# Merging the local layers into the one block: semaphores cleared during the state space's norm, first layer's inputs copied by halves

## The chip, the cores and the metric

The kernel runs on all 8 cores of one Trainium2 chip. Each core computes one batch entry of 512 tokens by 128 features, and the cores exchange nothing. The time is that of the slowest core, in device microseconds; a kernel's time is the median over its runs.

## The reference, cut to what matters

Four layers in a row, each followed by a residual sum and a layer norm without gain:

```python
x = _layernorm(x + _L0_attn_ref(x, ...))   # first attention
x = _layernorm(x + _L0_ffn_ref(x, ...))    # relative attention, then 32 experts, top 4
x = _layernorm(x + _L1_attn_ref(x, ...))   # state space over 512 tokens
x = _layernorm(x + _L1_ffn_ref(x, ...))    # two local layers
```

The change lies between the third norm and the first of the two local layers. A local layer begins like this:

```python
t1, t2 = jnp.split(t, 2, axis=-1)                     # shift_token
t2 = jnp.pad(t2, ((0, 0), (1, 0), (0, 0)))[:, :-1]    # the upper 64 features, one token late
h = jnp.concatenate([t1, t2], axis=-1)
qkv = h @ wqkv
```

It goes on with attention in windows of 64 tokens, a norm and a gated feed-forward network.

## The kernel before, in words

Features lie on the 128 partitions and the 512 tokens in the columns; P is 128, T is 512 and H is 256, half of the tokens (`p` counts the two halves). The engines are programmed by hand: each phase has a function for each engine, every dependence is a semaphore, and an engine works through its instructions in the order in which they are written.

The relative attention, the experts and the state space are phases whose programs follow one another inside one block (lines 2506 to 2542). A later phase takes over semaphore numbers of an earlier one. Inside the block SyncE clears them when they are done with and raises `c.cleared`, and each engine waits for `c.cleared` ahead of its next phase. After the state space the block ends for all engines. A second block (line 2544) holds only SyncE's clearing of the semaphores of the experts and the state space (`clear_semaphores`, line 157, with the range clear in line 164). Then `phase_local` (line 1756) opens a third block for both local layers (line 1820). At the end of a block all engines wait for one another.

The state space ends with a norm (`Norm`, line 95), by halves. VectorE adds the residual (line 1657) and raises `norm.y` once for each half; six in all by then. TensorE centres (line 121) and later sums the squares (line 125), and then runs three fillers (line 113), on constants. ScalarE squares, and takes the inverse root by Ln and Exp (lines 132, 135 and 137). VectorE multiplies the centred values by it (line 143) and raises `norm.done`.

A local layer needs its input in two parts, high and low, as 16-bit numbers in `hx_parts`, with the upper 64 rows shifted by one token. The high part is copied by halves: the lower rows by ScalarE (line 2159, `hx_low`), the upper rows by VectorE (`high_rows`, line 2205, `hx_high`). VectorE then makes the low parts from both halves at once, in lines 2271 and 2274 (`hx_rest`). For the second layer each half is copied when its residual sum is done (line 2350, `fed`); for the first layer the block boundary stands for that wait.

TensorE's program of a layer begins with eight warm-up matmuls of 384 columns on constants (`keep_warm`, line 1897), then waits for weights, constants and the high parts, and runs the first two products of the projections 0 and 1 (line 1892; eight matmuls of 512 columns), then waits for `hx_rest` and runs the third products. GpSimd waits for `hx_rest`, zeroes a part of `v_late` (line 1838) and keeps a copy of the input (line 1839); after that it adds the pairs of halves that VectorE makes of each projection (lines 2220 and 2223). All weights of the local layers are loaded earlier, during the attention and the experts.

Of the kernel before, what the change touches and what calls it, by code (L numbers as in the profile page):

```python
# [8 lines left out]
ALU = mybir.AluOpType  # L9
# [9 lines left out]
P = 128  # L19
# [75 lines left out]
class Norm:  # L95
# [1212 lines left out]
def phase_state_space(c):  # L1308
# [5 lines left out]
    with ExitStack() as ctx:  # L1314
# [236 lines left out]
        def vector(dve):  # L1551
# [204 lines left out]
def phase_local(c, out):  # L1756
# [7 lines left out]
    with ExitStack() as ctx:  # L1764
# [55 lines left out]
        with nc.Block() as block:  # L1820
            @block.sync
            def _(sp):
                for l in range(DEPTH):
                    for j in range(NT):

                        sp.wait_ge(v_copied, NT * l + j + 1)
                        sp.dma_start(v_late[LD:P, j], v[0:LD, j]).then_inc(v_shifted[j], 16)
                        if j + 1 < NT:
                            sp.dma_start(v_late[0:LD, j + 1], v[LD:P, j]).then_inc(v_shifted[j + 1], 16)
                for p in range(2):  # L1830
                    sp.wait_ge(out_ready, p + 1)
                    sp.dma_start(out[:, H * p:H * p + H], resid[p]).then_inc(stored, 16)
                sp.wait_ge(stored, 32)

            @block.gpsimd
            def _(pool):
                pool.wait_ge(hx_rest, 2)
                nc.gpsimd.memset(v_late[0:LD, 0], 0.0).then_inc(late_zeroed, 1)
                nc.gpsimd.tensor_copy(c.outer[:], c.resid[:]).then_inc(first_kept, 1)
                for l in range(DEPTH):  # L1840
                    def normalise_probs(u):

                        for n in range(2):
                            part = probs[u % 2][:, 2 * n:2 * n + 2]
                            pool.wait_ge(inverted, 2 * (UNITS * l + u) + n + 1)
                            nc.gpsimd.tensor_tensor(part, part, prec[u % 2][:, 2 * n:2 * n + 2].unsqueeze(2).to_broadcast([P, 2, P]),  # L1846
                                                    ALU.mult).then_inc(p_normed, 1)

                    def carry(p):
                        pool.wait_ge(first_kept, 1)  # L1850
                        pool.wait_ge(attended, 2 * l + p + 1)
                        nc.gpsimd.tensor_tensor(c.outer[:, H * p:H * p + H], c.outer[:, H * p:H * p + H], resid[p], ALU.add).then_inc(carried, 1)

                    def add_halves(i):
                        q, mm = PROJECTIONS[i]
                        pool.wait_ge(halves, 2 * NT * l + i + 1)
                        if q and mm >= 2:

                            pool.wait_ge(k_done, NT * l + mm - 1)
                        nc.gpsimd.tensor_tensor(tsum[mm % 2][:] if q else qf[:, mm], th[i % TH][:, 0], th[i % TH][:, 1],  # L1860
                                                ALU.add).then_inc(k_summed if q else q_summed, 1)

                    def normalise_keys(mm):
                        pool.wait_ge(k_inverse, NT * l + mm + 1)
                        pool.wait_ge(k_summed, NT * l + mm + 1)
                        nc.gpsimd.tensor_tensor(kf[:, mm], tsum[mm % 2][:], rinv[mm % 2][:], ALU.mult).then_inc(k_done, 1)

                    for i in range(5):
                        add_halves(i)
                    normalise_keys(0)  # L1870
                    add_halves(5)
                    normalise_keys(1)
                    add_halves(6)
                    add_halves(7)
                    normalise_keys(2)
                    normalise_probs(0)
                    normalise_keys(3)
                    for u in range(1, UNITS):
                        normalise_probs(u)
                    if l == DEPTH - 1:  # L1880
                        carry(0)
                        carry(1)

            @block.tensor
            def _(pe):
                for l in range(DEPTH):
                    w = c.local[l]

                    def multiply(to, of, by, parts=range(3)):

                        for n in parts:
                            last = nc.tensor.matmul(to, of[:, int(n == 1)], by[:, int(n == 2)], start=(n == 0), stop=(n == 2))  # L1892
                        return last

                    def keep_warm(n, to):
                        for _ in range(n):
                            nc.tensor.matmul(to, identb, consts.bf[:, 0:to.shape[-1]], start=True, stop=True)  # L1897

                    def project(i, parts=range(3)):

                        q, mm = PROJECTIONS[i]
                        if i >= 2:
                            pe.wait_ge(halves, 2 * NT * l + i - 1)
                        for half in range(2):
                            last = multiply(bank[2 * (i % 2) + half], w.columns(q, half, P * mm, P), hx_parts, parts)
                        if 2 in parts:
                            last.then_inc(projected, 1)

                    def key_norms(mm):
                        pe.wait_ge(squared, 2 * NT * l + at_of(1, mm) + 1)  # L1910
                        if mm:
                            pe.wait_ge(k_ss_read, NT * l + mm)
                        nc.tensor.matmul(k_ss_ps, consts.ones_blk, sq_k[mm % 2][:], start=True, stop=True).then_inc(k_ss, 1)  # L1913

                    def query_norms():

                        pe.wait_ge(squared, 2 * NT * l + at_of(0, NT - 1) + 1)
                        for mm in range(NT):
# [654 lines left out]
```

## Time and profile before

| | us |
|---|---|
| runs of the kernel, median (lowest to highest, 3 runs) | 369.5 (367.34 to 370.22) |
| the profiled execution | 369.36 |
| its span on core 2, the slowest | 367.2 |
| spans of the other cores | 363.8 to 367.1 |
| TensorE busy on core 2 | 340.9 (93%) |
| VectorE busy | 243.2 (66%) |
| ScalarE busy | 208.1 (57%) |
| GpSimd busy | 130.2 (35%) |

The span goes from the first to the last instruction of a core, and the execution's own time is a little longer. Starts are given from the start of the span. TensorE's matmuls are pipelined and their ends are modelled, so two of them overlap in the rows, and the time from start to start is what one costs.

### The profile page before, as it was taken

The numbers are of one execution on the slowest core, as the hardware profiler recorded it, in microseconds if no ns is written. First come the engines' busy times: TensorE is split into PE (matmuls) and PEld (weight loads), VectorE is DVE, ScalarE is ACT, GpSimd is POOL, SyncE is SP. The second block draws the span as 40 slices with busy tenths as digits, with TensorE's granted clock in tenths as the row PEclk, the third lists the DMA queues.
The fourth block names the chain that finished last, engine by engine and source line by source line (L and its number), as shares of the span: only waits on it lengthen the run. The fifth ranks groups of instructions, "written<-read, shape, count | busy, mean of one in ns | idle before, by whom it ended". The sixth has DMA issues, their size and how long they took to land. (4 is left out here: it accounts for less than half of the span.)

```text
span 367.2 us, 5843 instructions; the slowest of 8 cores (363.8 to 367.2 us)
## 1 busy us (share of the span) xinstructions
PE 340.9 (93%) x2110; PEld 171.0 (47%) x2110; DVE 243.2 (66%) x490; ACT 208.1 (57%) x463; POOL 130.2 (35%) x136
## 2 busy tenths in 40 slices
PE   4988798999999999899999999789999999999995
PEld 3654232332332333443444565545356765356764
DVE  0589897887687622568868358757668647768632
ACT  2761234466575766366675386332698373598464
POOL 4058444546200000007975003006765103855400
PEclk9999999999999999989999998999999999999999
DMA  6575991000090000527643000000130000030000
GB/s 167 163 207 129 278 332 36 1 0 3 29 312 26 3 0 0 153 90 235 182 150 142 0 2 1 2 0 0 31 73 2 2 1 0 18 78 9 2 2 29
DMA packets 9892, 26.51 MB, mean 72 GB/s; under 512 B 1596, under 2 KB 5180, under 8 KB 9084
## 3 DMA queue, kind: packets, MB, share of 16 engines
q1 hardware_dynamic: 9720, 26.01, 24.1%
q8 instruction: 17, 0.28, 0.3%
q14 instruction: 11, 0.09, 0.1%
q10 hardware_dynamic: 144, 0.13, 0.1%
HBM read 22.01 MB, written 2.95 MB: 68 GB/s over the span
## 5 line engine op out<-in xcount | busy, mean ns | idle before, releaser
L816 ACT ACTIVATE probs<-psum 128x512 f32<-128x512 f32 x64 | 37.8, 596 | 35.4 <-PE psum L637 29.9
L905 DVE TENSOR_REDUCE row_max<-psum 128x1 f32<-128x512 f32 x64 | 40.9, 684 | 13.6 <-PE psum L617 13.3
L1076 POOL TENSOR_TENSOR hidden_parts<-hidden_gated,hidden_parts 128x512 f16<-128x512 f32 x22 | 27.3, 1255 | 25.0 <-ACT hidden_parts L1158 24.8
L2151 ACT ACTIVATE l_probs<-psum,l_negmax,l_rq 128x128 f32<-128x128 f32 x64 | 28.4, 456 | 5.6 <-DVE l_negmax L2249 5.6
L1158 ACT ACTIVATE hidden_parts<-hidden_gated 128x512 f16<-128x512 f32 x32 | 19.5, 629 | 12.5 <-DVE hidden_gated L1247 5.2
L529 POOL TENSOR_TENSOR early_room<-early_room 128x512 f32<-128x512 f32 x16 | 20.4, 1294 | 16.6 <-DVE early_room L899 16.6
L1846 POOL TENSOR_TENSOR l_probs<-l_probs,l_prob_inverse 128x256 f32<-128x256 f32 x32 | 18.9, 612 | 16.6 <-DVE l_prob_inverse L2254 16.6
L535 POOL TENSOR_TENSOR rot_lo<-early_room,rot_hi 128x512 f16<-128x512 f32 x16 | 18.3, 1156 | 18.2 <-ACT rot_hi L809 18.2
L635 PE MATMUL psum<-rot_hi,angle_hi 128*128 128x512 f16 x64 | 24.6, 385 | 0.0
L636 PE MATMUL psum<-rot_lo,angle_hi 128*128 128x512 f16 x64 | 24.3, 379 | 0.0
L637 PE MATMUL psum<-rot_hi,angle_lo 128*128 128x512 f16 x64 | 24.3, 379 | 0.0
L607 PE MATMUL psum<-angle_hi,rot_hi 128*128 128x512 f16 x64 | 19.5, 381 | 2.5 <-ACT rot_hi L809 1.4
L809 ACT ACTIVATE rot_hi<-early_room 128x512 f16<-128x512 f32 x16 | 10.0, 624 | 17.3 <-POOL early_room L529 17.2
L1860 POOL TENSOR_TENSOR keys<-l_halves 128x512 f32<-128x512 f32 x8 | 10.2, 1274 | 24.3 <-DVE l_halves L2223 24.2
L1070 POOL MEMSET gate_run_on<- 128x128 f32 x1 | 0.2, 204 | 50.4 <-DVE resid L933 50.4
L683 PE MATMUL psum<-probs,v_aug 128*32 128x512 f32 x128 | 16.8, 604 | 0.0
L700 PE MATMUL psum<-consts 128*128 128x256 f32 x56 | 15.6, 405 | 1.2 <-DVE early_room L899 1.2
L2243 DVE TENSOR_REDUCE l_maxraw<-psum 128x4 f32<-128x512 f32 x16 | 11.0, 689 | 5.7 <-PE psum L1952 5.7
L635 PEld LDWEIGHTS psum<-rot_hi,angle_hi 128*128 128x128 f16 x64 | 6.2, 97 | 16.4 <-issue 12.7
L640 PE MATMUL psum<-q_parts,k_parts 64*128 64x512 bf16 x64 | 12.3, 380 | 1.3 <-issue 1.2
L1247 DVE SCALAR_TENSOR_TENSOR hidden_gated<-psum,values 128x512 f32<-128x512 f32 x20 | 13.0, 681 | 0.3 <-DMA values<-gate_rows 0.3
L2151 ACT ACTIVATION_READ_ACCUMULATOR l_probs<-psum,l_negmax,l_rq 128x1 f32 x64 | 13.0, 202 | 0.0
(370 smaller groups left out, 826.9 us busy)
## 6 DMA issues: line engine op xcount, KB each, us to landing
values<-gate_rows SPq DMA_DIRECT2D x10, 512.0 KB, 5.0
early_room<-in_l_weights SPq DMA_DIRECT2D x1, 2075.5 KB, 11.1
l_weights<-in_l_weights SPq DMA_DIRECT2D x1, 2075.5 KB, 10.2
keys<-in_keys SPq DMA_DIRECT2D x1, 2048.0 KB, 12.4
values<-in_values SPq DMA_DIRECT2D x1, 2048.0 KB, 19.5
values<-values SPq DMA_DIRECT2D x14, 128.0 KB, 2.3
l_consts<-in_l_consts SPq DMA_DIRECT2D x1, 1104.0 KB, 7.1
early_room<-in_ss_weights SPq DMA_DIRECT2D x1, 949.0 KB, 12.1
```

The lines of the kernel that those rows point to most:

```text
L529: nc.gpsimd.tensor_tensor(rot[:, r], half[:, r // 2, r % 2, 0], half[:, r // 2, r % 2, 1], ALU.add).then_inc(rot_ready, 1)
L535: nc.gpsimd.tensor_tensor(rot_lo[u % 3][:, r], rot[:, r], rot_hi[u % 3][:, r], ALU.subtract).then_inc(rot_split, 1)
L607: nc.tensor.matmul(rough_banks(u, k)[rr], rot_hi[u % 3][:, 2 * pair + rr, q_tile], angle_hi[:], start=True, stop=False)
L635: nc.tensor.matmul(ps, angle_hi[:, keys], rot_hi[t % 3][:, r], start=start, stop=False)
L636: nc.tensor.matmul(ps, angle_hi[:, keys], rot_lo[t % 3][:, r], start=False, stop=False)
L637: return nc.tensor.matmul(ps, angle_lo[:, keys], rot_hi[t % 3][:, r], start=False, stop=not start)
L816: nc.scalar.activation(probs[(4 * t + j) % 3][:, 2 * pair + rr], score_banks(t, j, pair)[rr], ACT.Exp, scale=SCALE).then_inc(exped, 1)
L905: nc.vector.tensor_reduce(row_max[:, k, pair, rr:rr + 1], rough_banks(u, k)[rr], AX_X, ALU.max).then_inc(maxed, 1)
L1076: nc.gpsimd.tensor_tensor(hg_parts[x % (BEHIND + 1)][:, 1], hg[x % BEHIND][:], hg_parts[x % (BEHIND + 1)][:, 0], ALU.subtract).then_inc(po ...
L1158: nc.scalar.activation(hg_parts[x % (BEHIND + 1)][:, 0], hg[x % BEHIND][:], ACT.Copy).then_inc(high_ready, 1)
L1846: nc.gpsimd.tensor_tensor(part, part, prec[u % 2][:, 2 * n:2 * n + 2].unsqueeze(2).to_broadcast([P, 2, P]), ALU.mult).then_inc(p_normed, 1)
L2151: last = nc.scalar.activation(probs[u % 2][:, slot], score[u % 2][n][:, P * e:P * e + P], ACT.Exp, bias=negmax[u % 2][:, slot:slot + 1], s ...
```

## The change

The local layers become a phase like the others: `phase_local` returns the five programs, and they stand in the one block behind the state space's. The second and the third block are gone. The state space gets a program for SyncE, which waits for the last `norm.y` of its norm, clears the semaphores of the experts and the state space and raises `c.cleared` to 3; each engine waits for that ahead of its local program. VectorE's part of the state space's norm moves behind that wait, into the local program, and is done by halves, each followed by the copy of the upper rows of its half. ScalarE's copy of a half waits for that half of the norm. The first layer has six warm-up matmuls in place of eight. The rest of `phase_local` is only indented differently.

```diff
 class Norm:
     def vector(self, dve, n, out):
-        nc = self.c.nc
         for p in range(2):
-            dve.wait_ge(self.inverse, 2 * n + p + 1)
-            nc.vector.tensor_tensor(out[p], self.cent_ps[p], self.rstd[p], ALU.mult).then_inc(self.done, 1)
+            self.vector_half(dve, n, p, out)
+
+    def vector_half(self, dve, n, p, out):
+        dve.wait_ge(self.inverse, 2 * n + p + 1)
+        self.c.nc.vector.tensor_tensor(out[p], self.cent_ps[p], self.rstd[p], ALU.mult).then_inc(self.done, 1)
...
 def phase_state_space(c):
+        def sync(sp):
+            sp.wait_ge(c.norm.y, 2 * (NORM_SS - NORM_LN2) + 2)
+            clear_semaphores(sp, c.used_last)
+            sp.sem_inc(c.cleared, 1)
...
             for n in range(L_PIECES - 2, L_PIECES):
                 c.local[1].low(dve, n)
-            c.norm.vector(dve, NORM_SS, resid)
 
-        return Programs(None, gpsimd, tensor, scalar, vector), ph.sems
+        return Programs(sync, gpsimd, tensor, scalar, vector), ph.sems
...
 def phase_local(c, out):
-        with nc.Block() as block:
-            @block.sync
-            def _(sp):
+        def sync(sp):
...
-                keep_warm(8, bank[6][:, 0:3 * P])
+                keep_warm(8 if l else 6, bank[6][:, 0:3 * P])
...
                 for p in range(2):
-                    if l:
-                        act.wait_ge(fed, p + 1)
+                    act.wait_ge(fed if l else norm.done, p + 1 if l else 2 + p + 1)
                     nc.scalar.activation(hx_parts[0:LD, 0, H * p:H * p + H], resid[p][0:LD, :], ACT.Copy, scale=HX_SCALE).then_inc(hx_low, 1)
...
                 if l == 0:
-                    high_rows(0)
-                    high_rows(1)
+                    for p in range(2):
+                        norm.vector_half(dve, NORM_SS, p, resid)
+                        dve.wait_ge(norm.done, 2 + p + 1)
+                        high_rows(p)
...
+        return Programs(sync, gpsimd, tensor, scalar, vector)
...
 def build(nc, d, out):
         space, space_sems = phase_state_space(c)
+        c.used_last = experts_sems + space_sems
+        release_semaphores(nc, {s.num: s for s in c.used_last}.values())
+        local = phase_local(c, out)
...
                 experts.tensor(pe)
                 pe.wait_ge(c.cleared, 2)
                 space.tensor(pe)
+                pe.wait_ge(c.cleared, 3)
+                local.tensor(pe)
...
-        with nc.Block() as block:
-            @block.sync
-            def _(sp):
-                clear_semaphores(sp, experts_sems + space_sems)
-
-        release_semaphores(nc, {s.num: s for s in experts_sems + space_sems}.values())
-        phase_local(c, out)
```

GpSimd, ScalarE and VectorE get the same two lines as TensorE, each with its own engine; SyncE gets `space.sync(sp)` and `local.sync(sp)`. In the diff the body of `phase_local` is shown at its new place only where a line is new.

## Rows read from the trace of the kernel before

**Rows 1.** The view of cores: span and granted TensorE clock of each.
```profile
core 0: 364.5 us, clock 0.999
...
core 2: 367.2 us, clock 0.990
```

**Rows 2.** The chain of waits, 200 to 260 us: start us, us, what.
```profile
246.53 1.46 PE psum L1897 x8
...
251.05 0.67 DVE l_halves L2223
```

**Rows 3.** Timeline, 237 to 250 us: start, us, engine, line; [idle before <-releaser].
```profile
241.12 0.75 DVE L1657 TENSOR_TENSOR resid<-resid,psum 128x256 f32<-128x256 f32 x2 [1.23 <-PE psum L1494]
...
243.74 1.46 PE L113 MATMUL psum<-consts 128*128 128x256 f32 x6
...
244.46 0.42 DVE L143 TENSOR_TENSOR resid<-psum,norm_rstd 128x256 f32<-128x256 f32 x1 [1.38 <-ACT norm_rstd L137]
244.82 0.42 ACT L137 ACTIVATE norm_rstd<-norm_rstd 128x256 f32<-128x256 f32 x1
245.27 0.42 DVE L143 TENSOR_TENSOR resid<-psum,norm_rstd 128x256 f32<-128x256 f32 x1 [0.39 <-ACT norm_rstd L137]
...
246.50 0.72 ACT L2159 ACTIVATE l_hx_parts<-resid 64x256 f16<-64x256 f32 x2 [1.26 <-PEq L2544]
246.53 1.46 PE L1897 MATMUL psum<-l_bf_consts 128*128 128x384 bf16 x8 [1.33 <-PEq L2544]
...
247.82 2.54 PE L1892 MATMUL psum<-l_hx_parts,l_split 128*128 128x512 f16 x11
247.93 0.69 DVE L2274 SCALAR_TENSOR_TENSOR l_hx_parts<-resid,l_hx_parts 64x512 f16<-64x512 f32 x1
248.67 0.52 POOL L1838 MEMSET values<- 64x512 f32 x1 [18.23 <-DVE l_hx_parts L2274]
249.14 0.60 POOL L1839 COPY outer<-resid 128x512 f32<-128x512 f32 x1
```

**Rows 4.** Line 164 within 240 to 250 us: durations ns, first and last start.
```profile
L164 SPq EVENT_SEMAPHORE_RANGE_CLEAR  x2: 67/96/125, 246.0 to 246.1; - x2
```

**Rows 5.** Core 2's windows: us, busy and (x) for PE, PEld, DVE, ACT, POOL; PEclk, DMA.
```profile
156.00:158.00 2.00, 2.00 (x7) 0.64 (x5) 1.90 (x8) 0.60 (x1) 0.00 (x0) 0.50 0.87 374
...
245.20:246.50 1.30, 0.00 (x0) 0.01 (x1) 0.42 (x1) 0.04 (x1) 0.00 (x0) 1.00 0.00 0
```

**Rows 6.** Timeline, 301.5 to 308 us, where the second layer's inputs are copied.
```profile
303.76 0.48 DVE L2350 SCALAR_TENSOR_TENSOR resid<-psum,early_room,resid 128x256 f32<-128x256 f32 x1 [0.48 <-PE psum L2033]
304.28 0.42 ACT L2159 ACTIVATE l_hx_parts<-resid 64x256 f16<-64x256 f32 x1 [0.88 <-DVE resid L2350]
304.28 0.29 DVE L2205 TENSOR_SCALAR l_hx_parts<-resid 64x255 f16<-64x255 f32 x1
...
304.95 2.75 PE L1892 MATMUL psum<-l_hx_parts,early_room 128*128 128x512 f16 x12
```

**Rows 7.** Timeline, 204 to 210.5 us, where the state space follows the experts.
```profile
208.59 0.42 DVE L143 TENSOR_TENSOR resid<-psum,norm_rstd 128x256 f32<-128x256 f32 x1 [0.39 <-ACT norm_rstd L137]
...
209.16 1.10 PE L1427 MATMUL psum<-resid,early_room 128*128 128x512 f32 x2 [0.21 <-DVE resid L143]
```

**Rows 8.** Timeline, 145.5 to 152 us, SyncE after the residual sum.
```profile
147.72 0.74 DVE L933 TENSOR_TENSOR resid<-resid,psum 128x256 f32<-128x256 f32 x2
...
148.49 0.33 SPq L1057 DMA_DIRECT2D sel_w<-in_sel_w  x1
```

**Rows 9.** Core 2's timeline, 150.4 to 166 us: start, us, engine, line.
```profile
155.82 0.63 PE L1082 MATMUL psum<-x_parts,key_parts 128*128 128x512 f16 x1
...
161.13 0.60 PE L1130 MATMUL psum<-consts,gate_value 128*32 128x128 f32 x4
```

**Rows 10.** Core 0's timeline over the same two instructions.
```profile
154.54 0.38 PE L1082 MATMUL psum<-x_parts,key_parts 128*128 128x512 f16 x1
...
158.57 0.61 PE L1130 MATMUL psum<-consts,gate_value 128*32 128x128 f32 x4
```

More of the change, by code:

```diff
@@ new lines, in sync @@
+        def sync(sp):
+            for l in range(DEPTH):
+                for j in range(NT):
+                    sp.wait_ge(v_copied, NT * l + j + 1)
+                    sp.dma_start(v_late[LD:P, j], v[0:LD, j]).then_inc(v_shifted[j], 16)
+                    if j + 1 < NT:
+                        sp.dma_start(v_late[0:LD, j + 1], v[LD:P, j]).then_inc(v_shifted[j + 1], 16)
+            for p in range(2):
+                sp.wait_ge(out_ready, p + 1)
+                sp.dma_start(out[:, H * p:H * p + H], resid[p]).then_inc(stored, 16)
+            sp.wait_ge(stored, 32)
@@ new lines, in gpsimd, with normalise_probs, carry, add_halves @@
+        def gpsimd(pool):
+            pool.wait_ge(hx_rest, 2)
+            nc.gpsimd.memset(v_late[0:LD, 0], 0.0).then_inc(late_zeroed, 1)
+            nc.gpsimd.tensor_copy(c.outer[:], c.resid[:]).then_inc(first_kept, 1)
+            for l in range(DEPTH):
+                def normalise_probs(u):
+                    for n in range(2):
+                        part = probs[u % 2][:, 2 * n:2 * n + 2]
+                        pool.wait_ge(inverted, 2 * (UNITS * l + u) + n + 1)
+                        nc.gpsimd.tensor_tensor(part, part, prec[u % 2][:, 2 * n:2 * n + 2].unsqueeze(2).to_broadcast([P, 2, P]),
+                                                ALU.mult).then_inc(p_normed, 1)
+                def carry(p):
+                    pool.wait_ge(first_kept, 1)
+                    pool.wait_ge(attended, 2 * l + p + 1)
+                    nc.gpsimd.tensor_tensor(c.outer[:, H * p:H * p + H], c.outer[:, H * p:H * p + H], resid[p], ALU.add).then_inc(carried, 1)
+                def add_halves(i):
+                    q, mm = PROJECTIONS[i]
+                    pool.wait_ge(halves, 2 * NT * l + i + 1)
+                    if q and mm >= 2:
+                        pool.wait_ge(k_done, NT * l + mm - 1)
+                    nc.gpsimd.tensor_tensor(tsum[mm % 2][:] if q else qf[:, mm], th[i % TH][:, 0], th[i % TH][:, 1],
+                                            ALU.add).then_inc(k_summed if q else q_summed, 1)
+                def normalise_keys(mm):
+                    pool.wait_ge(k_inverse, NT * l + mm + 1)
+                    pool.wait_ge(k_summed, NT * l + mm + 1)
+                    nc.gpsimd.tensor_tensor(kf[:, mm], tsum[mm % 2][:], rinv[mm % 2][:], ALU.mult).then_inc(k_done, 1)
+                for i in range(5):
+                    add_halves(i)
+                normalise_keys(0)
+                add_halves(5)
+                normalise_keys(1)
+                add_halves(6)
+                add_halves(7)
+                normalise_keys(2)
+                normalise_probs(0)
+                normalise_keys(3)
+                for u in range(1, UNITS):
+                    normalise_probs(u)
+                if l == DEPTH - 1:
+                    carry(0)
+                    carry(1)
@@ L2510, in _ @@
                 experts.sync(sp)
+                space.sync(sp)
+                local.sync(sp)
             @block.gpsimd
@@ L2518, in _ @@
                 space.gpsimd(pool)
+                pool.wait_ge(c.cleared, 3)
+                local.gpsimd(pool)
             @block.tensor
@@ L2534, in _ @@
                 space.scalar(act)
+                act.wait_ge(c.cleared, 3)
+                local.scalar(act)
             @block.vector
@@ L2542, in _ @@
                 space.vector(dve)
[L2544 to L2550 removed]
+                dve.wait_ge(c.cleared, 3)
+                local.vector(dve)
 def kernel(**inputs):
```

872 lines of the change are left out of this document (409 added, 463 removed).

## The prediction, made before the changed kernel was run

> **What bounds the kernel now.** I read the view of cores first: spans lie between 363.8 and 367.2 us, and core 2 ends last at clock 0.990, core 0 at 364.5 and 0.999 [rows 1]. The page's profiled execution took 369.36 us, 2.16 us more than core 2's span; the median of the runs shown is 369.5, 0.14 us above it. I work against 369.36 and add 0.14 at the end. A change in the hand-over between two stages has to be read there and not from busy shares, so the chain of waits came next. Around 246 us it runs through TensorE alone: eight warm-up matmuls (line 1897) and then the first projections (line 1892), with no engine's data in between [rows 2]. What stood ahead of the warm-ups is the timeline's to show [rows 3].
>
> There the reader is to see four things. The norm's last multiply on VectorE ends at 245.27 + 0.42 = 245.69. Nothing is started then until 246.50, when ScalarE copies its rows of the first layer's input, and 246.53, when TensorE starts the warm-ups; both were let go by the sequencer of TensorE at line 2544, the extra block that clears semaphores. That is a gap of 0.81 us, and it holds both block boundaries and two range clears of 67 and 125 ns [rows 4]. TensorE was idle for all of the window 245.20 to 246.50, at clock 1.00 and a DMA share of 0.00 [rows 5]. Last, the copies end at 246.50 + 0.72 = 247.22, but the first projection starts at 247.82, because eight warm-ups of (247.82 − 246.53) / 8 = 0.161 us stand ahead of it. So what ends last at the hand-over is first the boundary and then the warm-ups, not the input. From multiply to first projection it is 247.82 − 245.69 = 2.13 us.
>
> **The change, part by part.**
>
> *The boundary and the clears.* The two block boundaries go (0.81 us). SyncE now waits for the last residual halves, which end at 241.12 + 0.75 = 241.87 [rows 3], clears, and raises a semaphore. In the same kind of wait earlier SyncE issued 0.03 us after VectorE's sum (147.72 + 0.74 = 148.46, then 148.49) [rows 8]; the two clears add 0.067 + 0.125 [rows 4]. So the word is out at about 241.87 + 0.03 + 0.19, near 242.1; the rows don't show how long SyncE needs between them, and 0.2 us for it would still be 242.3. The new wait stands on five engines. Behind it on VectorE are two small memsets and the norm's first multiply at 244.46, on TensorE the warm-ups after the fillers end at 243.74 + 1.46 = 245.20, on ScalarE the first copy after the last Exp ends at 244.82 + 0.42 = 245.24, on GpSimd nothing before the input's low parts, and on SyncE only DMAs of the local layers' values. The tightest is VectorE with over 2 us of cover. I cost it at nothing; between 0 and 0.1 us. That a wait inside one block costs no more than its data shows where the state space follows the experts: multiply ends at 208.59 + 0.42 = 209.01, TensorE's matmul on it starts at 209.16, 0.15 later [rows 7].
>
> *The input's copies by halves.* The second layer does just this work, and its rows serve as durations [rows 6]: VectorE's sum ends at 303.76 + 0.48 = 304.24, both copies start at 304.28 (0.04 later), ScalarE's takes 0.42 and VectorE's 0.29, and the first projection starts at 304.95, that is 304.95 − 304.70 = 0.25 after ScalarE's end. For the first layer, now:
> - half 0: multiply 244.46 to 244.88; VectorE's copy 244.92 to 245.21; that is ahead of the second multiply's start at 245.27, with 0.06 us to spare, so the second multiply stays where it is (cost 0, at most 0.05). ScalarE's copy follows its last Exp: 245.27 to 245.69.
> - half 1: multiply ends 245.69; ScalarE's copy 245.73 to 246.15; VectorE's copy ends 245.73 + 0.29 = 246.02.
> - first projection by its input: 246.15 + 0.25 = 246.40.
>
> *The warm-ups.* Six in place of eight for the first layer, and nothing holds them but the fillers: 245.20 + 6 × 0.161 = 246.17. They are done 0.23 us ahead of the input. (Eight would end at 246.49 and cost 0.09.) If the fillers' modelled end is early, or the several waits ahead of the warm-ups take time, 0.2 us are covered; in the worst case I can build from rows they start only when the multiply ends, and the projection starts at 245.69 + 0.97 + 0.15 = 246.81.
>
> *The low parts.* The projections' third products wait for both subtractions on VectorE, 0.69 us each [rows 3]: 246.02 + 2 × (0.04 + 0.69) = 247.48. TensorE comes to them after eight matmuls; eleven take 2.54 us with the last one's 0.38 in it, so 0.216 a step [rows 3], 246.40 + 8 × 0.216 = 248.13. There are 0.65 us of cover.
>
> *GpSimd.* Its memset and its copy start behind the low parts and take until 249.14 + 0.60 = 249.74 today, 1.12 after 248.62; now until about 248.60. What it does next needs VectorE's first pair of halves, done at 251.05 + 0.67 = 251.72 today [rows 2], and at 250.30 after a shift of 1.42. Cover 1.7 us.
>
> **The sum.** First projection at 246.40 in place of 247.82: 1.42 us less, which is 0.81 of the boundary, 0.72 − 0.46 = 0.26 of copies put ahead, and 247.82 − (247.22 + 0.25) = 0.35 of warm-ups no longer in the way. Bounds: 0.15 in place of 0.25 from copy to matmul [rows 7] gives 1.52; the warm-ups late gives 247.82 − 246.81 = 1.01. I take 1.42, because the second layer does the same instructions with the same waits ahead. All later work hangs on TensorE, VectorE and ScalarE from there, no weight is still on its way (DMA share 0.00), so the shift goes through to the end on every core. 369.36 − 1.42 = 367.94; by the median 369.5 − 1.42 = 368.1 us, 0.38% less.
>
> **The rivals.**
>
> *The clock falls at the start of the projections.* On core 2 TensorE had been left without work, and the clock was 0.50 in the window 156 to 158 [rows 5], which is 1.2 of 2.4 GHz. From its first matmul of line 1082 to the gates' turn (line 1130) it took 161.13 − 155.82 = 5.31 us [rows 9], core 0 at full clock 158.57 − 154.54 = 4.03 [rows 10]: 1.28 us. If two warm-ups fewer let that happen here, it takes back 1.28: 367.94 + 1.28 = 369.22, by the median 369.4. Against it: the idle 1.30 us of today left the clock at 1.00 [rows 5], and afterwards TensorE idles some 0.23. The Trainium skill ("TensorE: Matmul & The Clock Gate", Part 1: The HAM clock gate) has it that the array is gated to half its clock when it has been short of work; by that rule fewer warm-ups speak against the change, and the window of rows 5 at 1.00 doesn't bear it out for this place.
>
> *The gain is given back.* Some engine or transfer later that doesn't move with the inputs holds the first attention units; the time stays at 369.5. The nearest one in the rows is GpSimd with 1.7 us of cover, so little speaks for it.
>
> *The clear comes late (the slower side, and the case in which the change doesn't do what it says).* If SyncE gets to its clears only when the engines have drained, as it does today at 246.0 to 246.1 [rows 4], the wait has become a barrier, and the norm's first multiply on VectorE stands behind it: 244.46 becomes about 246.2, all later steps move by 1.74, and the first projection starts at 246.40 + 1.74 = 248.14, 0.32 after today's: 369.68, by the median 369.8. It decides from a clear at 244.46 on; the change is slower than before once the clear is later than 244.46 + 1.42 = 245.88, four us after what it waits for. Rows 8 speak against it.
>
> **How the numbers follow.** Forecast (1.0 to 1.5 us less) 0.83; clock 0.06; given back 0.05; late clear 0.03; 0.03 for none of these. The forecast's own range is 368.0 to 368.5 about a median, but three runs of one kernel lie between 367.34 and 370.22, and of the 2.7 us between cores 2 and 0 [rows 1], 161.13 − 158.57 = 2.56 are there by the gates' turn [rows 9, 10], which the change doesn't touch and which can fall differently in each execution. That scatter moved by 1.42 reaches from 365.9 to 368.8; with the rivals' 369.4 to 369.8 I give 366.3 to 369.6. Over 1% (3.7 us), about what a measurement of this kernel can tell from no change, is beyond every term: the whole hand-over is 2.13 us. By scatter alone, faster by over 1% has 0.07, slower by over 1% 0.03, within 1% 0.90.
>
> **What would show it.** Between the norm's last multiply and the first projection about 0.7 us in place of 2.13; ScalarE's first copy directly after its last Exp and before the second multiply's end; VectorE's second multiply 0.03 us after the Exp, not later; the range clears near 242; the warm-ups from the fillers' end and done before the input; clock 1.00 around them; from the first projection to the end the same length as before. Wrong would be: an idle stretch on any engine that ends with the clear, warm-ups running into the input's arrival, GpSimd's first addition later than VectorE's halves, or a stage after 250 us that is longer than today.

## The result, and the profile after

Over 20 runs of each kernel the median fell from 369.96 to 368.02 us. The ratios here and below are not those of the medians: they leave out the few runs in which the cores of a die ran at a lower clock and the time was some per cent longer. By them the changed kernel takes 0.9956 of the time, with a 95% interval of 0.9941 to 0.9971: 0.44% less, between 0.29 and 0.59%. The forecast was 368.1 us and 0.38% less.

The profiled execution's own time is not what to compare, since the slowest core differs from one execution to the next. The view of cores of the changed kernel:

```profile
core 0: 361.9 us, clock 0.999
...
core 5: 366.7 us, clock 0.992
core 6: 366.5 us, clock 0.991
```

Core 0 ran 2.6 us shorter than core 0 of the kernel before [rows 1], and core 5 is the slowest now, with a clock of 0.992. What the change did is read between two marks that every core has: the start of the last residual sums of the state space, and the first projection. Before, it was 6.69 to 6.71 us on all eight cores; now it is 5.28 or 5.29 on seven of them and 5.32 on core 5. From the norm's last multiply to the first projection it was 2.13 us on all eight and is 0.71 on seven and 0.74 on core 5. From the first projection to the end of the span it was 119.38 to 119.59 us before, and is 119.40 to 119.80 now (the spans are read to 0.1 us, so these lengths hold to 0.05). So 1.42 us are gone at the hand-over, and what follows has hardly changed.

The timeline of core 5 at the hand-over (start, us, engine, line; in brackets how long the engine was idle before and what let it go). Line numbers have moved: 1657 is 1664, 143 is 145, 1897 is 1899, 1892 is 1894, 2205 is 2204.

```profile
241.68 0.75 DVE L1664 TENSOR_TENSOR resid<-resid,psum 128x256 f32<-128x256 f32 x2 [1.23 <-PE psum L1501]
...
243.70 0.06 DVE L2199 MEMSET l_hx_parts<- 64x2 f16 x1
...
244.30 1.46 PE L113 MATMUL psum<-consts 128*128 128x256 f32 x6
...
245.02 0.42 DVE L145 TENSOR_TENSOR resid<-psum,norm_rstd 128x256 f32<-128x256 f32 x1 [1.26 <-ACT norm_rstd L137]
...
245.39 0.42 ACT L137 ACTIVATE norm_rstd<-norm_rstd 128x256 f32<-128x256 f32 x1
245.48 0.29 DVE L2204 TENSOR_SCALAR l_hx_parts<-resid 64x256 f16<-64x256 f32 x1
245.59 1.14 PE L1899 MATMUL psum<-l_bf_consts 128*128 128x384 bf16 x6
245.71 0.40 ACT L2159 ACTIVATE l_hx_parts<-resid 64x256 f16<-64x256 f32 x1
245.84 0.42 DVE L145 TENSOR_TENSOR resid<-psum,norm_rstd 128x256 f32<-128x256 f32 x1
...
246.30 0.42 ACT L2159 ACTIVATE l_hx_parts<-resid 64x256 f16<-64x256 f32 x1 [0.18 <-DVE resid L145]
...
247.00 2.75 PE L1894 MATMUL psum<-l_hx_parts,l_split 128*128 128x512 f16 x12 [0.27 <-ACT l_hx_parts L2159]
247.34 0.68 DVE L2275 SCALAR_TENSOR_TENSOR l_hx_parts<-resid,l_hx_parts 64x512 f16<-64x512 f32 x1
248.15 0.52 POOL L1841 MEMSET values<- 64x512 f32 x1 [16.81 <-DVE l_hx_parts L2275]
```

Against [rows 3] the reader is to see this. ScalarE's first copy starts at 245.71, a little before the row of its last Exp ends at 245.81, and before the norm's second multiply. That multiply starts at 245.84, 0.03 after the Exp's end, as before. ScalarE's second copy starts 0.04 after it, and the first projection follows 0.28 behind that copy (0.25 on the other cores). TensorE names ScalarE's copy as what let it go. The six warm-ups, which started at 245.59, are over by then. The low parts are done at 248.02, and GpSimd follows them at 248.15.

The range clears on SyncE (durations in ns, first and last start):

```profile
L166 SPq EVENT_SEMAPHORE_RANGE_CLEAR  x2: 67/95/123, 242.5 to 242.6; - x2
```

They stand right behind the residual sum's end at 242.43, where before they came at 246.0 to 246.1 [rows 4], and VectorE's memsets at 243.70 come right after its own earlier work, without an idle time. The windows around it, as in [rows 5] (us; busy and number for PE, PEld, DVE, ACT, POOL; clock, DMA share, GB/s):

```profile
244.30:245.70 1.40, 1.40 (x8) 1.15 (x7) 0.64 (x2) 1.34 (x4) 0.00 (x0) 1.00 0.00 0
245.70:247.00 1.30, 1.03 (x8) 0.42 (x5) 1.17 (x4) 0.83 (x3) 0.00 (x0) 1.00 0.00 0
```

TensorE is busy for 1.40 of 1.40 us and then for 1.03 of 1.30, and the clock is 1.00.

### The profile page after: what moved, and what is told of

It reads as the page before. It is cut to its first block, busy times and chain, and to the rows that moved or that the text cites. A ratio compares the mean times of both kernels' runs of the same rounds, so it can differ in the third digit from the quotient of the medians.

```text
span 366.7 us, 5820 instructions; the slowest of 8 cores (361.7 to 366.7 us)
## 1 busy us (share of the span) xinstructions
PE 340.3 (93%) x2108; PEld 171.0 (47%) x2108; DVE 244.6 (67%) x490; ACT 208.7 (57%) x463; POOL 130.3 (36%) x136
## 4 chain that ended last, share of the span: by engine, by line
PE 71%; DVE 9%; ACT 8%; POOL 5%; issue 4%; DMA 2%; DVEq 0%; POOLq 0%
PE psum L1894 6%; PE psum L637 4%; PE psum L685 4%; PE psum L1084 4%; PE psum L1085 4%; PE psum L1086 4%; PE psum L639 4%; PE psum L638 4%; PE psum L609 3%; ACT l_probs L2152 3%; PE psum L642 2%; POOL early_room L531 2%; PE psum L619 2%; PE psum L1995 2%; PE psum L1986 2%
## 5 line engine op out<-in xcount | busy, mean ns | idle before, releaser
L702 PE MATMUL psum<-consts 128*128 128x256 f32 x56 | 16.5, 423 | 1.2 <-DVE early_room L901 1.2
L702 PEld LDWEIGHTS psum<-consts 128*128 128x128 f32 x56 | 10.8, 208 | 5.8 <-issue 2.6
```

Source lines behind the costliest of these rows:

```text
L702: nc.tensor.matmul(ps[:, 0:H], c.ones, c.consts[:, 1:3].rearrange("p k n -> p (k n)"), start=True, stop=True)
```

## The experiments

All differ from the kernel before or the changed one by the lines shown. The fourth to sixth columns are the traces' (median of the eight cores), the last the ratio to the kernel before, run beside each, with its interval.

| kernel | from | what | sums to first projection | multiply to first projection | first projection to end | ratio |
|---|---|---|---|---|---|---|
| before | | | 6.70 | 2.13 | 119.46 | 1 |
| changed | | | 5.28 | 0.71 | 119.51 | 0.9956 (0.9941 to 0.9971) |
| b_warm4 | before | 4 warm-ups | 6.36 | 1.79 | 119.50 | 0.9985 (0.9973 to 0.9997) |
| b_one_boundary | before | one boundary | 6.20 | 1.63 | 119.44 | 0.9977 (0.9962 to 0.9992) |
| a_whole_copies | changed | no halves | 5.65 | 1.08 | 119.46 | 0.9966 (0.9949 to 0.9983) |
| a_late_clear | changed | clear late | 6.46 | 0.71 | 119.48 | 0.9978 (0.9959 to 0.9997) |
| a_warm8 | changed | 8 warm-ups | 5.28 | 0.71 | 119.44 | 0.9951 (0.9934 to 0.9968) |
| a_warm0 | changed | no warm-ups | 5.28 | 0.71 | 119.48 | 0.9947 (0.9926 to 0.9969) |
| a_warm0_fill0 | changed | nor fillers | 5.27 | 0.71 | 120.87 | 0.9986 (0.9972 to 1.0) |
| a_fill0 | changed | no fillers | 5.28 | 0.71 | 119.46 | 0.9962 (0.9936 to 0.9988) |

**Warm-ups alone, in the kernel before.**

```diff
-                    keep_warm(8, bank[6][:, 0:3 * P])
+                    keep_warm(8 if l else 4, bank[6][:, 0:3 * P])
```

> The kernel before with four warm-up matmuls in place of eight ahead of the first local layer, nothing else. Theory (the hand-over is a sum of 0.81 boundary, 0.26 copies and 0.35 warm-ups): the projections are then held by the input alone; from the norm's last multiply to the first projection 1.78 us in place of 2.13 (from the start of the residual sums 6.35 in place of 6.70), and 0.35 us less in all, about 0.1%. Rival 'only the boundary counted': it stays at 2.13. Rival 'the warm-ups hold the clock': also 1.78, but a granted clock under 1.00 between 245 and 260 us, projections 0.43 us apart in place of 0.216, and some 1.3 us more in all.

```profile
245.69 0.42 DVE L143 TENSOR_TENSOR resid<-psum,norm_rstd 128x256 f32<-128x256 f32 x1 [0.39 <-ACT norm_rstd L137]
...
246.92 0.72 ACT L2159 ACTIVATE l_hx_parts<-resid 64x256 f16<-64x256 f32 x2 [1.26 <-PEq L2544]
246.95 0.81 PE L1897 MATMUL psum<-l_bf_consts 128*128 128x384 bf16 x4 [1.32 <-PEq L2544]
...
247.90 2.32 PE L1892 MATMUL psum<-l_hx_parts,l_split 128*128 128x512 f16 x10
```

The timeline of core 1 shows the boundary as before, 246.11 to 246.92 (0.81). The projection comes 0.26 after the copies' end at 247.64, and no longer behind the warm-ups: 1.79 us after the multiply, 0.34 less. The warm-up term stands, and the clock stayed at 1.00.

**One boundary.** SyncE's clears go into the first block, the second block goes, the rest stays.

```diff
+        def sync(sp):
+            sp.wait_ge(c.norm.y, 2 * (NORM_SS - NORM_LN2) + 2)
+            clear_semaphores(sp, c.used_last)
+            sp.sem_inc(c.cleared, 1)
...
-        with nc.Block() as block:
-            @block.sync
-            def _(sp):
-                clear_semaphores(sp, experts_sems + space_sems)
```

> The kernel before with the semaphores cleared inside the first block, as in the changed kernel, and without the second block; the local layers stay a block of their own, with copies after both halves and eight warm-ups. Theory: the 0.81 us is two block boundaries and 0.19 of clears; with equal boundaries one is 0.31, so the first copy starts 0.3 to 0.4 us after the multiply (0.81 before), and multiply to first projection is 1.6 to 1.7 us in place of 2.13. Rival 'the jump into the long local program is what costs': 0.6 us or more to the first copy, 1.9 or more to the projection.

```profile
242.65 0.42 DVE L143 TENSOR_TENSOR resid<-psum,norm_rstd 128x256 f32<-128x256 f32 x1 [0.39 <-ACT norm_rstd L137]
...
243.37 0.72 ACT L2164 ACTIVATE l_hx_parts<-resid 64x256 f16<-64x256 f32 x2 [0.76 <-PEq L2512]
243.40 1.46 PE L1902 MATMUL psum<-l_bf_consts 128*128 128x384 bf16 x8 [0.83 <-PEq L2512]
...
244.70 1.67 PE L1897 MATMUL psum<-l_hx_parts,l_split 128*128 128x512 f16 x7
```

From 243.07 to 243.37 it is 0.30 us, and to the first projection 1.63. So taking away the boundary with the clears in it saved 0.50 us, and the other one costs 0.31, in which the jump into the long program is contained. The rival's 0.6 us or more for that jump is out; what share of the 0.31 it has, this run does not tell.

**No halves.** The norm's two multiplies stand in the state space's program again, and all copies wait for the second.

```diff
+            c.norm.vector(dve, NORM_SS, resid)
...
-                    act.wait_ge(fed if l else norm.done, p + 1 if l else 2 + p + 1)
+                    act.wait_ge(fed if l else norm.done, p + 1 if l else 4)
...
+                    dve.wait_ge(norm.done, 4)
                     for p in range(2):
-                        norm.vector_half(dve, NORM_SS, p, resid)
-                        dve.wait_ge(norm.done, 2 + p + 1)
                         high_rows(p)
```

> The changed kernel, but both copies of the input wait for both halves of the norm (the norm's multiplies stand in the state space's program again). Theory: ScalarE's two copies take 0.72 us from 0.04 after the multiply's end, and the projection comes 0.25 later: 1.01 us in place of 0.71, 0.30 us more in all than the changed kernel. Rival 'the warm-ups or the queue hold TensorE anyway': 0.71 to 0.75.

```profile
245.78 0.42 DVE L145 TENSOR_TENSOR resid<-psum,norm_rstd 128x256 f32<-128x256 f32 x1 [0.39 <-ACT norm_rstd L137]
...
246.29 0.72 ACT L2160 ACTIVATE l_hx_parts<-resid 64x256 f16<-64x256 f32 x2 [0.55 <-DVE resid L145]
...
247.27 1.46 PE L1895 MATMUL psum<-l_hx_parts,l_split 128*128 128x512 f16 x6 [0.60 <-ACT l_hx_parts L2160]
```

It is 1.07 or 1.08 us on seven cores, 0.37 more than the changed kernel, where 0.30 was expected. The missing part is ahead of the first copy: it starts 0.09 after the multiply (246.20 to 246.29), where the second copy of the changed kernel starts 0.04 after it. What makes these 0.05 us was not tried. The rival's 0.71 to 0.75 is out.

**A late clear.**

```diff
-            sp.wait_ge(c.norm.y, 2 * (NORM_SS - NORM_LN2) + 2)
+            sp.wait_ge(c.norm.inverse, 2 * NORM_SS + 2)
```

> The changed kernel, but SyncE waits for the last inverse root of the norm in place of the last residual sum before it clears. It measures what a late clear costs, the forecast's slower rival. Theory: SyncE starts 0.03 us after ScalarE's last Exp, clears 0.19 and raises the semaphore, so VectorE's memsets and first multiply come about 0.3 us after that Exp in place of 0.78 before its end, and everything behind moves by 1.05 to 1.15 us: from the start of the residual sums to the first projection 6.3 to 6.45 us (5.28 in the changed kernel, 6.70 before). Rival 'the wait is mostly covered': under 5.8. Rival 'a clear costs far more than its 0.19': 6.7 or more, no faster than before.

```profile
244.41 0.42 ACT L137 ACTIVATE norm_rstd<-norm_rstd 128x256 f32<-128x256 f32 x1
...
245.13 1.15 PE L1899 MATMUL psum<-l_bf_consts 128*128 128x384 bf16 x6 [0.35 <-SPq L166]
245.14 0.06 DVE L2199 MEMSET l_hx_parts<- 64x2 f16 x1 [2.48 <-SPq L166]
...
245.26 0.42 DVE L145 TENSOR_TENSOR resid<-psum,norm_rstd 128x256 f32<-128x256 f32 x1
...
247.17 2.75 PE L1894 MATMUL psum<-l_hx_parts,l_split 128*128 128x512 f16 x12 [0.89 <-ACT l_hx_parts L2159]
...
L166 SPq EVENT_SEMAPHORE_RANGE_CLEAR  x2: 67/95/123, 244.9 to 245.0; - x2
```

The Exp ends at 244.83, the clears start at 244.9 and 245.0, and TensorE and VectorE, let go by SyncE's line 166, start at 245.13 and 245.14, 0.31 after the Exp. With the two memsets ahead of it the first multiply comes 0.43 after the Exp. From the sums to the first projection it is 6.46 us, 1.18 more than in the changed kernel, and a hair beyond the 6.3 to 6.45 expected: the way over SyncE was taken as 0.22 and is 0.31, and the multiply behind the memsets was expected about 0.3 after the Exp. This is how the slower rival would have looked; the clear would have had to come 0.24 us later still to end level with the kernel before.

**Eight warm-ups, none, and none with no fillers.** The changes are one number in `keep_warm(8 if l else 6, ...)`, and in the last the fillers of the state space's norm:

```diff
-            c.norm.tensor(pe, NORM_SS, halves_of(c.resid), (1, 0, 3))
+            c.norm.tensor(pe, NORM_SS, halves_of(c.resid), (0, 0, 0))
```

> The changed kernel with eight warm-ups in place of six. Theory: they end 0.09 us after the input is there, so multiply to first projection is 0.80 us in place of 0.71, and no difference that the time can show. If the fillers and warm-ups run as closely as in the changed kernel's trace, where six took 0.2 us less than the way to the input, 0.75 to 0.85. Rival 'eight are needed for the clock': clock or later stages better than in the changed kernel, by more than 0.1 us from the first projection to the end (119.5).

> The changed kernel without any warm-up ahead of the first local layer (eight stay ahead of the second). TensorE is then idle for about 1.2 us between the norm's fillers and the first projection. Theory (warm-ups are not needed at this place, since 1.30 idle us at the boundary left the clock at 1.00 before): first projection still 0.71 us after the multiply, clock 1.00 up to 300 us, 119.5 us from there to the end, same time. Rival 'fewer warm-ups cost the clock': clock 0.50 in a stretch of the projections, and about 1.3 us more from the first projection to the end, on some cores at least.

> The changed kernel without warm-ups and without the one filler ahead of and the three behind the state space's norm, so that TensorE has only the norm's eight matmul passes in some 6 us. Theory: here the clock may fall, as on core 2 before (0.50 in 156 to 158 us after idle time): if it does, the first projections are 0.43 us apart and 1.3 us are lost on the cores that it hits; multiply to first projection stays at 0.71. Rival 'the clock holds at this place whatever TensorE does': 119.5 us from the first projection to the end on all cores.

Core 0 with eight warm-ups:

```profile
241.30 1.46 PE L113 MATMUL psum<-consts 128*128 128x256 f32 x6
...
242.59 1.46 PE L1899 MATMUL psum<-l_bf_consts 128*128 128x384 bf16 x8
...
242.83 0.42 DVE L145 TENSOR_TENSOR resid<-psum,norm_rstd 128x256 f32<-128x256 f32 x1
...
243.96 1.24 PE L1894 MATMUL psum<-l_hx_parts,l_split 128*128 128x512 f16 x5
```

The eight start at 242.59, though the fillers' row ends at 241.30 + 1.46 = 242.76. TensorE takes the next matmul before the last one's modelled end, and that is worth 0.17 us here. Eight then issue until 242.59 + 8 × 0.161 = 243.88, and the projection starts at 243.96, when its input is there. The cost that I gave to eight, 0.09, is nothing.

Without warm-ups the projections start as early and the clock stays at 1.00 on all eight cores up to 360 us, apart from the falls near 155 and 226 us that most of these kernels have on some cores, before the hand-over. Without fillers as well it fell on five of the eight cores. Windows of core 4, before and behind the first projection at 243.30:

```profile
239.40:243.30 3.90, 1.36 (x6) 0.62 (x5) 2.42 (x8) 3.00 (x8) 0.00 (x0) 1.00 0.00 0
...
243.20:246.20 3.00, 2.90 (x8) 1.05 (x9) 1.14 (x2) 0.00 (x0) 1.07 (x2) 0.53 0.00 0
```

TensorE had been busy for 1.36 of 3.90 us. The clock is then 0.53, and twelve matmuls that take 2.75 us elsewhere take 4.44:

```profile
243.30 4.44 PE L1894 MATMUL psum<-l_hx_parts,l_split 128*128 128x512 f16 x12 [2.49 <-ACT l_hx_parts L2159]
```

On the five cores it is 120.86 to 121.10 us from the first projection to the end, on the other three 119.40 to 119.48: 1.4 to 1.6 us for one fall, where core 2's had cost 1.28 [rows 9, 10]. The ratio went to 0.9986; it gave back most of the change. The fall is not one of that execution alone: over its ten runs the granted clock, averaged over all cores, was 0.992, and 0.997 over the runs of the kernel without warm-ups but with fillers. The Trainium skill ("TensorE: Matmul & The Clock Gate", Part 1: The HAM clock gate) says that the array is held at half its clock after it has been short of work, and here this case's trace agrees, with the 0.53 above; two warm-ups fewer were not such a shortage.

**Warm-ups without fillers.** The same diff as the last, with six warm-ups kept.

> The changed kernel with its six warm-ups, but without the state space norm's four fillers. In the kernel with neither, the clock fell at the first projections on five of eight cores (0.50, about 1.4 us each), in the one with fillers and no warm-ups on none. This run tells whether it is the fillers or simply some work. Theory (TensorE's work in the whole stretch from the norm to the first projection counts, not where it lies): with six warm-ups, about 1.0 us of work, no core or few cores fall, 119.5 us from the first projection to the end on most. Rival 'the fillers, inside the norm, are what holds it': the clock falls as without both, on several cores, from 244 us or earlier, 120.9 us from first projection to end.

No core's clock fell between 240 and 360 us. Windows of core 1, whose first projection starts at 243.08:

```profile
239.18:243.08 3.90, 2.33 (x13) 1.22 (x12) 2.42 (x8) 2.99 (x8) 0.00 (x0) 1.00 0.00 0
...
243.00:246.00 3.00, 2.92 (x16) 1.63 (x17) 1.57 (x3) 0.57 (x2) 1.07 (x2) 1.00 0.00 0
```

The first row holds the 3.90 us ahead of that projection: TensorE was busy for 2.33 of them. In the kernel without both it is 1.36 in the same stretch on all eight cores, and with fillers alone 2.66 (core 4). So the fillers or the warm-ups are enough, and only without both the clock fell. The rival, that it must be the fillers, is out.

**First products by halves of the tokens**, a candidate. Six matmuls of 256 columns start on the first half of the input, in the banks that the norm is done with, and the rest follow on the second. First for the first layer, then for both (four warm-ups ahead of the first layer, none ahead of the second).

```diff
+                pe.wait_ge(hx_low, 2 * l + 1)
+                pe.wait_ge(hx_high, 2 * l + 1)
+                for i, half in ((0, 0), (1, 0), (1, 1)):
+                    high_products(i, half, slice(0, H))
                 pe.wait_ge(hx_low, 2 * l + 2)
                 pe.wait_ge(hx_high, 2 * l + 2)
-                for i in range(2):
-                    project(i, range(2))
+                high_products(0, 0, slice(H, T))
+                high_products(0, 1, slice(0, T))
+                for half in range(2):
+                    high_products(1, half, slice(H, T))
```

> The changed kernel with the first products of the projections done by halves of the tokens: six matmuls of 256 columns wait only for the first half of the input, and the rest follow when the second half is there; four warm-ups. A candidate for a kernel faster than both. Theory: the first projection starts 0.25 us after ScalarE's first copy, before the second multiply's end or within 0.25 us after it; the work up to the third products is the same number of columns, so these start 0.4 to 0.5 us earlier against the residual sum, and the time falls by 0.4 to 0.5 us, 0.12%, less than the interval shows. Rival 'six more matmuls and weight loads eat it': loads of 0.1 us each beside matmuls of 0.11 us make the half-wide ones 0.15 or more apart, and 0 to 0.2 us are left. Rival 'the low parts are late then': TensorE waits for the input's low parts, gain 0.2 or less.

```profile
245.88 0.42 DVE L145 TENSOR_TENSOR resid<-psum,norm_rstd 128x256 f32<-128x256 f32 x1
...
246.41 1.90 PE L2056 MATMUL psum<-l_hx_parts,l_split 128*128 128x256 f16 x14
...
247.39 0.69 DVE L2294 SCALAR_TENSOR_TENSOR l_hx_parts<-resid,l_hx_parts 64x512 f16<-64x512 f32 x1
...
248.15 1.03 PE L1894 MATMUL psum<-l_hx_parts,l_split 128*128 128x512 f16 x4
```

The half-wide products start at 246.41, 0.11 after the multiply. The third products start at 248.15, 1.85 after the multiply; in the changed kernel they start eight matmuls after 0.71, so at 0.71 + 8 × 0.216 = 2.44. That is 0.59 sooner, more than the 0.4 to 0.5 expected. From the sums to the end it is 124.09 to 124.38 us (124.68 to 125.09 in the changed kernel). The time of that run, 0.9957 (0.9938 to 0.9976), doesn't show it.

> The changed kernel with the first products by halves of the tokens in both local layers; four warm-ups ahead of the first layer, none ahead of the second, where the half-wide products of half 0 take their place. For the first layer alone the traces gave some 0.6 us less from residual sum to end (124.15 against 124.75). Theory: the second layer gives the same again, since its halves come 1.3 us apart and eight warm-ups lie between: from the residual sum to the end 123.5 us. Rival 'low parts late': in the second layer the third products wait for VectorE's low parts, which are done 1.06 us after the first projection today, so 0.3 to 0.4 of gain in the second layer. Rival 'clock': without the eight warm-ups it falls at the second layer, 1.3 us lost on some cores.

From the sums to the end it is 123.47 to 123.61 us on seven cores and 123.88 on one: the second layer gave 0.6 again. Neither rival came true: the gain is whole, and no core's clock fell around the second layer. The ratio to the kernel before is 0.9933 (0.9907 to 0.996).

**What sets the slowest core.** The selection weights are loaded with the experts' keys, on a semaphore of their own.

```diff
     def experts_load(self, sp, d):
+        sp.dma_start(self.sel_w[:], d["sel_w"]).then_inc(self.sel_here, 16)
         sp.dma_start(self.keys[:], d["keys"]).then_inc(self.experts_here, 16)
...
             sp.wait_ge(norm.y, 2)
-            sp.dma_start(w[:], d["sel_w"]).then_inc(loaded, 16)
```

> The changed kernel with the experts' selection weights (17 KB) loaded with the experts' keys and values, in a tile of their own, in place of the load after the attention's residual sum, which VectorE waits for at 151 to 153 us. It tests what sets the slowest core: on core 2 before, that load let VectorE go at 152.88, on core 0 at 151.61, and the clock then fell on core 2 alone. Theory: VectorE starts 0.05 us after the norm's Exp, about 1.0 us sooner on cores like 0 and 1.7 on cores like 2, the clock at 152 to 160 us stays at 1.00 on all cores, and the slowest core's excess over the fastest falls from 3 to 5 us to 1 to 2: 2 to 3.5 us less in all than the changed kernel, a ratio near 0.988. Rival 'another load takes its place as the last one' (the keys' split or the local weights' transfer): 0 to 1 us. Rival 'the clock falls there anyway': 1 to 1.5 us less.

VectorE's first use of these weights on cores 4 and 5 of the changed kernel, and on core 3 with the early load:

```profile
150.30 0.91 DVE L1194 SCALAR_TENSOR_TENSOR ln_scaled<-psum,sel_w,norm_rstd 128x256 f32<-128x256 f32 x2 [1.38 <-DMA sel_w<-in_sel_w]
...
153.64 0.88 DVE L1194 SCALAR_TENSOR_TENSOR ln_scaled<-psum,sel_w,norm_rstd 128x256 f32<-128x256 f32 x2 [3.21 <-DMA sel_w<-in_sel_w]
```
```profile
151.41 0.48 DVE L1195 SCALAR_TENSOR_TENSOR ln_scaled<-psum,sel_w,norm_rstd 128x256 f32<-128x256 f32 x1 [1.08 <-ACT norm_rstd L139]
```

In the changed kernel the load lets VectorE go on all cores, after 1.38 us of idle time on core 4 and 3.21 on core 5; it landed 3.0 to 4.9 us after its issue. With the early load the norm's Exp does, after 1.07 to 1.09 on all eight. No clock fell between 150 and 220 us, the spans lie between 361.6 and 363.6 us (361.7 to 366.7 in the changed kernel), and the ratio is 0.9893 (0.9856 to 0.9929), some 2.3 us below the changed kernel's. Cores like core 4, which had waited 0.3 us for the load, gained nothing, against the 1.0 expected (the shortest spans are 361.6 and 361.7 us): the multiplies that took 0.88 us together behind the late load now wait for the second Exp in between. The gain is all on the cores that had been slow, and those set the time.

How much of the lag was the load's shows on cores 4 and 5 of the changed kernel. Here are the residual sums ahead of the load's issue, first core 4, then core 5, and core 5's clock behind the wait:

```profile
146.46 0.75 DVE L935 TENSOR_TENSOR resid<-resid,psum 128x256 f32<-128x256 f32 x2
...
147.97 0.75 DVE L935 TENSOR_TENSOR resid<-resid,psum 128x256 f32<-128x256 f32 x2
```
```profile
156.00:160.00 4.00, 3.92 (x11) 1.35 (x11) 3.76 (x14) 1.48 (x3) 0.00 (x0) 0.57 0.39 166
```

Of the 5.0 us between their spans, 147.97 − 146.46 = 1.51 are there before the load is issued, 3.21 − 1.38 = 1.83 are the longer wait for it, and 1.4 come from the first use of the weights to the state space's last residual sums, 88.04 us on core 5 and 86.65 on core 4; 0.3 follow later. In those 1.4 lies the clock's fall, which core 4 doesn't have. In the twelve traces with the late load (before, changed, and ten experiments) the clock fell near 155 us on 24 of 96 cores. On each of them the load had landed 3.98 us or more after its issue, and seven cores were spared with a load as late; with the early load none of 16 cores had that fall. So the late load brings both the wait and, on most of the cores with the latest landings, the fall. Over the runs, the slowest core was behind the fastest by 4.2 us on average in the changed kernel and by 1.3 with the early load. The expectation had the fall on core 2 of the kernel before alone; it was on core 6 too (0.50 from 156 to 158 us), whose span was 367.1.

**Both in one kernel.**

> Both of the last two in one kernel, a candidate for one that beats the kernel before and the changed one. Theory: the gains add, 3 to 4.5 us less than the changed kernel, a ratio to the kernel before of 0.984 to 0.988. Rival: not more than one of them alone, where a stage in between takes the shift up.

The median was 363.96 us beside 369.49 of the kernel before, and the ratio is 0.9865 (0.9828 to 0.9902), with spans of 360.4 to 362.4 us. Its median is the lowest here, with 364.97 for the early load alone and 366.89 for the halves alone in the same series; by the ratios' intervals it is not told apart from the early load alone. Its trace holds both gains: VectorE waits 1.07 or 1.08 us for the Exp on all cores, and from the sums to the end it is 123.5 to 123.9 us. Against the changed kernel's 0.9956 it is 0.91%, some 3.4 us, inside the 3 to 4.5 expected.

## Why the prediction was right, and where a term was off

**The hand-over.** All of its path stands in the trace: 0.71 us from multiply to first projection, on seven of eight cores to the hundredth, and 1.42 less from the sums to it. The second layer's rows, where such copies had been seen [rows 6], gave the durations. That the median came within 0.1 us of 368.1 is partly luck: in these runs the kernel before stood at 369.96 and not 369.5, and the medians fell by 1.94, of which 1.42 are the change; the other 0.5 I take for scatter between executions.

**Its terms.** The sum held, but two of its three terms were mis-sized against each other. By the experiments the kernel without halves lies 6.70 − 5.65 = 1.05 below the kernel before, of which 0.34 are warm-ups (b_warm4), so the boundary is worth 0.71 and not 0.81, since a plain wait takes some 0.10 of it; and the halves are worth 5.65 − 5.28 = 0.37 and not 0.26. The warm-ups' 0.35 came out at 0.34. That the two errors cancel is no accident: I split 1.42 by taking the first copy to start at once when the boundary is gone, and it doesn't.

**The warm-ups.** "Eight would end at 246.49 and cost 0.09" was wrong: I had taken the fillers' modelled end for the time at which TensorE is free. The change from eight to six brought nothing by itself (a_warm8), and the six could go too.

**The clear.** It was out in time, as the rows of SyncE had said. Its way from the awaited instruction to the next was counted as 0.22 us; a_late_clear shows 0.31. With two us of cover ahead of the first multiply neither matters.

**The rivals.** In the changed kernel the clock stayed at 1.00. The mechanism is real at this place (a_warm0_fill0), but needs TensorE to lose fillers and warm-ups alike; its price was 1.4 to 1.6 and not 1.28. Nothing was given back later: 119.46 and 119.51 us are the medians from the first projection to the end. The late clear, made by hand, shows that rival's mechanism, but at a higher price than it was given: with the clears at 244.9 and 245.0 the first multiply starts at 245.26, some 0.4 us after the first clear, where the prediction had 0.2 (246.0 to 246.2).

**The scatter.** I had put core 2's lag down to what happens before 165 us and left it outside. a_sel_early shows it for the larger part: one load of 17 KB, awaited on all cores, and the clock's fall behind it make 3.2 of the 5.0 us between cores 5 and 4. Another 1.5 are older than the load, and what makes them is open. The change's 1.4 us pass through to the median because every core has them.

## What to carry to other kernels

In this kernel a phase boundary inside one block cost what its data cost, 0.1 us and less from the multiply to the copy, where the end of a block cost 0.31 us and the one with the clears 0.50; what must be done at the boundary (the clears) can stand on an idle queue, provided that its wait is satisfied well before the others come to theirs. When the slowest of eight cores counts, compare the cores of one execution before looking for gains: a stage in which they part, here behind a small load issued late, can be worth more than a hand-over that is the same on all. And measure a small change between two marks of the trace that all cores have; here that gave 1.42 us to the hundredth where 20 runs gave 1.1 to 2.2.

## What the runs showed of the hardware that I had not expected

The next matmul issues before the modelled end of the one ahead: 0.17 us for matmuls of 256 columns in 32 bits (fillers' row to 242.76, warm-ups from 242.59). The chain of waits can mislead for the same reason. For core 5 of the changed kernel it goes back through the warm-ups and the fillers, though the projection's own row names ScalarE's copy:

```profile
244.46 1.29 PE psum L113 x6
245.76 0.98 PE psum L1899 x6
246.73 0.27 issue
247.00 2.33 PE psum L1894 x10
```

The 0.27 us of "issue" between warm-ups and projections are the wait for that copy. And the clock's fall hit five of eight cores that ran the same instructions, with TensorE equally busy: 1.36 of the 3.90 us ahead of the first projection on core 4, where it fell, and 1.37 on core 3, which was spared (first projections at 243.30 and 243.20).

```profile
239.30:243.20 3.90, 1.37 (x6) 0.62 (x5) 2.42 (x8) 3.00 (x8) 0.00 (x0) 1.00 0.00 0
```

What tells these cores apart the runs don't show.
